# Int8 feed-forward stage: input clamp on GpSimd, residual add on VectorE, part of the integer conversion on ScalarE

## The diff under test

In the first pass, GpSimd subtracts the rounding constant and takes the minimum with 127 in place, then takes the maximum with -128 and writes bf16 `q`; VectorE's clamp, ScalarE's conversion and the buffer `y_int` go. In the second pass ScalarE converts blocks 0 and 1 of the six to bf16, VectorE shifts the other four and clamps all six from both sides; the residual add moves from GpSimd to VectorE, behind the scaling of both halves. The loops of GpSimd's first pass and of ScalarE's second pass are written out in full.

```diff
--- before.py
+++ after.py
@@ -1880,7 +1880,6 @@
 
         flat = m.c_sb[:].rearrange("p t d -> p (t d)")
         scaled = flat[:, 0:4 * D].rearrange("p (u k d) -> p u k d", u=2, d=D)
-        y_int = sb("y_int", [P, TB * D])
         q = sb("q", [P, TB, D], BF16)
         qT = sb("qT", [P, 2, DC, S], BF16)
         silu = sb("silu", [P, RING, S])
@@ -1905,11 +1904,13 @@
         turned, stored = m.sem("d_turned"), m.sem("d_stored")
         products, silus, hidden, maxed = m.sem("d_products"), m.sem("d_silus"), m.sem("d_hidden"), m.sem("d_maxed")
         h_rounded, h_clamped, h_shifted = m.sem("h_rounded"), m.sem("h_clamped"), m.sem("h_shifted")
+        act_shifted = m.sem("h_act_shifted")
         down, outs, added, written = m.sem("d_down"), m.sem("d_outs"), m.sem("d_added"), m.sem("d_written")
         block = ctx.enter_context(nc.Block())
         out_dram = out.rearrange("b (t p) d -> b p t d", p=P)
         SIZES = [P] * (IB - 1) + [INNER - (IB - 1) * P]
         PARTS = ((P, 0, IB - 1), (SIZES[-1], IB - 1, IB))
+        ACT_SHIFTS = 2
         IN_SCALES, H_SCALES = 4, 7
 
         def part(ap, rows, lo, hi, t):
@@ -1937,17 +1938,19 @@
             nc.gpsimd.partition_all_reduce(tops[:, 0, 1:2], tops[:, 0, 0:1], P, RED.max).then_inc(spread, 1)
             pool.wait_ge(spread, 1)
 
+            for b in range(B):
+
+                here = y_sb[:, b * TB:(b + 1) * TB, :]
+                pool.wait_ge(rounded, b + 1)
+                nc.gpsimd.tensor_scalar(here, here, -MAGIC, QMAX, ALU.add, ALU.min).then_inc(shifted, 1)
+                pool.wait_ge(shifted, b + 1)
+                wait(pool, turned, DC * b)
+                nc.gpsimd.tensor_scalar(q[:], here, -QMAX - 1, None, ALU.max).then_inc(clamped, 1)
+
             pool.wait_ge(topped, 2)
             nc.gpsimd.partition_all_reduce(tops[:, 1, 1:2], tops[:, 1, 0:1], P, RED.max).then_inc(spread, 1)
             pool.wait_ge(spread, 2)
 
-            def step(t):
-                for half in range(2):
-                    wait(pool, outs, t.times(2, half + 1))
-                    here = m.x_sb[:, bass.ds(t.times(TB, 2 * half), 2), :]
-                    nc.gpsimd.tensor_tensor(here, here, scaled[:, half], ALU.add).then_inc(added, 1)
-
-            steps(pool, step, B, 2, 0, 0)
 
         @block.scalar
         def _(act):
@@ -1962,11 +1965,6 @@
             def round_in(t):
                 here = y_sb[:, bass.ds(t.times(TB), TB), :]
                 nc.scalar.activation(here, here, ACT.Identity, bias=magic[:, 0:1], scale=step_size[:, 0, 1:2]).then_inc(rounded, 1)
-
-            def shift_in(t):
-                wait(act, clamped, t.times(1, 1))
-                wait(act, turned, t.times(DC))
-                nc.scalar.activation(q[:].rearrange("p t d -> p (t d)"), y_int[:], ACT.Identity, bias=magic[:, 1:2]).then_inc(shifted, 1)
 
             def store_in(t):
                 wait(act, products, t.times(IB, -IB))
@@ -1986,8 +1984,6 @@
                         silu_of(t, i)
                     if i == 0 and t.plus(1).inside():
                         round_in(t.plus(1))
-                    if i == 2 and t.plus(1).inside():
-                        shift_in(t.plus(1))
                     if i == 4 and t.plus(1).inside():
                         store_in(t.plus(1))
 
@@ -2000,8 +1996,14 @@
                     nc.scalar.activation(here, here, ACT.Identity, bias=magic[0:rows, 0:1],
                                          scale=step_size[0:rows, 1, 1:2]).then_inc(h_rounded, 1)
 
+                wait(act, down, t.times(2, -2))
+                wait(act, h_rounded, t.times(2, 1))
+                nc.scalar.activation(hq[:, t.slot, 0:ACT_SHIFTS * S], part(h_sb, P, 0, ACT_SHIFTS, t), ACT.Identity,
+                                     bias=magic[:, 1:2]).then_inc(act_shifted, 1)
+
             act.wait_ge(scales, H_SCALES)
-            steps(act, down_step, B, 2, 0, 0)
+            for b in range(B):
+                down_step(Tile(0, b, 2, B))
 
         @block.vector
         def _(dve):
@@ -2022,11 +2024,6 @@
             c.link(nc.vector.tensor_scalar(up_step[:], m.up_scale[:], step_size[:, 0, 0:1], None, ALU.mult))
             assert c.n == IN_SCALES
 
-            def clamp_in(t):
-                wait(dve, rounded, t.times(1, 1))
-                wait(dve, shifted, t.times(1))
-                nc.vector.tensor_scalar(y_int[:].rearrange("p (t d) -> p t d", d=D), y_sb[:, bass.ds(t.times(TB), TB), :], MAGIC + QMAX, MAGIC - QMAX - 1, ALU.min, ALU.max).then_inc(clamped, 1)
-
             def hide(t, i):
                 rows = SIZES[i]
                 wait(dve, silus, t.times(IB, i + 1))
@@ -2041,8 +2038,6 @@
 
             def step(t):
                 for i in range(IB):
-                    if i == 1 and t.plus(1).inside():
-                        clamp_in(t.plus(1))
                     if t.inside():
                         hide(t, i)
                         if i >= 1:
@@ -2066,17 +2061,26 @@
                 nc.vector.tensor_tensor(scaled[:, half], ps_o[half][:].rearrange("p (k d) -> p k d", d=D),
                                         out_step[:].unsqueeze(1).broadcast_to([P, 2, D]), ALU.mult).then_inc(outs, 1)
 
+            def add_out(t, half):
+
+                wait(dve, outs, t.times(2, half + 1))
+                here = m.x_sb[:, bass.ds(t.times(TB, 2 * half), 2), :]
+                nc.vector.tensor_tensor(here, here, scaled[:, half], ALU.add).then_inc(added, 1)
+
             def integers(t):
 
                 wait(dve, down, t.times(2, -2))
                 for n, (rows, lo, hi) in enumerate(PARTS):
+                    lo = max(lo, ACT_SHIFTS)
                     wait(dve, h_rounded, t.times(2, n + 1))
                     nc.vector.tensor_scalar(hq[0:rows, t.slot, lo * S:hi * S], part(h_sb, rows, lo, hi, t), -MAGIC, QMAX,
                                             ALU.add, ALU.min).then_inc(h_shifted, 1)
                 for n, (rows, lo, hi) in enumerate(PARTS):
                     here = hq[0:rows, t.slot, lo * S:hi * S]
+                    if n == 0:
+                        wait(dve, act_shifted, t.times(1, 1))
                     wait(dve, h_shifted, t.times(2, n + 1))
-                    nc.vector.tensor_scalar(here, here, -QMAX - 1, None, ALU.max).then_inc(h_clamped, 1)
+                    nc.vector.tensor_scalar(here, here, QMAX, -QMAX - 1, ALU.min, ALU.max).then_inc(h_clamped, 1)
 
             def down_step(t):
                 if t.inside():
@@ -2084,13 +2088,15 @@
                 if t.plus(-1).inside():
                     for half in range(2):
                         scale_out(t.plus(-1), half)
+                    for half in range(2):
+                        add_out(t.plus(-1), half)
 
             steps(dve, down_step, B, 2, 0, 1)
 
         @block.tensor
         def _(pe):
             def turn(t):
-                wait(pe, shifted, t.times(1, 1))
+                wait(pe, clamped, t.times(1, 1))
                 wait(pe, stored, t.times(DC))
                 for k in range(DC):
                     for i in range(TB):
```

## The computation

```python
QMAX = 127.0
def _act_fake_quant(x, clip_factor):
    scale = sigmoid(clip_factor) * jnp.max(jnp.abs(x)) / QMAX
    return jnp.clip(round(x / scale), -QMAX - 1.0, QMAX) * scale

xq = _act_fake_quant(x, clip_x[0])
gate = jnp.einsum('bsh,ih->bsi', xq, _weight_fake_quant(w_gate))
up = jnp.einsum('bsh,ih->bsi', xq, _weight_fake_quant(w_up))
h = _act_fake_quant(jax.nn.silu(gate) * up, clip_down[0])
ffn = jnp.einsum('bsi,hi->bsh', h, _weight_fake_quant(w_down))
x = x + ffn          # x inside is the layer norm of the outer x
```

## The kernel as it stood

| | before |
|---|---|
| median of three executions | 1087.37 us (1083.07, 1087.55, 1087.37) |
| profiled execution: time, span | 1085.91 us, 1084.2 us |
| first pass of the stage, first rounding to last maximum | 953.0 to 1026.2 us of the span |
| second pass, first rounding to last add | 1027.8 to 1080.6 us of the span |
| busy in 977.7 to 994.0 (two tiles of the first pass) | VectorE 16.30 of 16.30, ScalarE 13.85, TensorE 12.93, GpSimd 0 us |
| busy in 1043 to 1056 (second pass) | VectorE 13.00 of 13.00, ScalarE 9.83, TensorE 8.58, GpSimd 10.24 us |

### Profiler output for the unedited kernel

The page is one execution under the profiler, slowest core; times in us unless marked ns, Lnnn a source line. Parts: engine busy times, 40 slices in busy tenths (PEclk is TensorE's granted clock), DMA queues, the critical chain, the costliest instruction groups (busy, mean ns, idle before and its releaser), DMA issues. The chain is left out here.

```text
span 1084.2 us, 19771 instructions
## 1 busy us (share of the span) xinstructions
PE 838.7 (77%) x6089; PEld 495.4 (46%) x6110; DVE 813.8 (75%) x1506; ACT 657.4 (61%) x1208; POOL 417.9 (39%) x383
## 2 busy tenths in 40 slices
PE   0069999999999984589899869489999997257566
PEld 0025545554554542345555534366666675222233
DVE  4666777777777788368878764738978888869896
ACT  3227787877778764466565354666555557268680
POOL 2644756666576310145445310153333330000056
PEclk9999999999999998699999989589988988579876
DMA  9326343433434300000000020000000000000013
GB/s 313 94 50 161 79 102 85 88 90 82 94 78 104 91 7 1 0 1 2 0 0 1 1 87 7 2 1 2 1 2 0 0 1 1 1 0 0 1 48 108
DMA packets 103493, 48.41 MB, mean 45 GB/s; under 512 B 75384, under 2 KB 98552, under 8 KB 103432
## 3 DMA queue, kind: packets, MB, share of 16 engines
q1 hardware_dynamic: 37384, 43.46, 14.0%
q10 hardware_dynamic: 66048, 4.20, 3.8%
HBM read 34.26 MB, written 12.58 MB: 43 GB/s over the span
## 5 line engine op out<-in xcount | busy, mean ns | idle before, releaser
L573 ACT ACTIVATE probs<-ps_exp,tile_scale 128x512 f32<-128x512 f32 x320 | 210.9, 679 | 82.8 <-PE ps_exp L635 77.7
L380 DVE TENSOR_REDUCE rowmax<-ps_max 128x2 f32<-128x256 f32 (+3 forms) x256 | 201.6, 810 | 27.8 <-PE ps_max L619 27.0
L618 PE MATMUL ps_max<-ks,qs 66*128 66x384 f16 (+3 forms) x512 | 132.6, 314 | 70.8 <-DMA qs<-zeros 38.4
L634 PE MATMUL ps_exp<-qs,ks 66*128 66x384 f16 (+3 forms) x512 | 135.1, 307 | 16.6 <-ACT probs L573 15.8
L1082 POOL TENSOR_TENSOR square<-relu 128x512 f32<-128x512 f32 x64 | 77.0, 1207 | 98.6 <-ACT relu L1050 93.6
L1602 ACT ACTIVATE gate_sb<-c_g,a_t 128x128 f32<-128x128 f32 x256 | 72.9, 369 | 62.0 <-PE c_g L1796 61.7
L619 PE MATMUL ps_max<-mask_qk,ident 128*128 128x128 bf16 x512 | 105.5, 228 | 0.0
L618 PEld LDWEIGHTS ps_max<-ks,qs 66*128 66x128 f16 x512 | 51.1, 101 | 105.5 <-DVE rowmax L380 43.3
L635 PE MATMUL ps_exp<-mask_kq,ident 128*128 128x128 bf16 x512 | 97.3, 222 | 0.0
L634 PEld LDWEIGHTS ps_exp<-qs,ks 66*128 66x128 f16 x512 | 50.4, 98 | 99.0 <-issue 41.0
L648 PE MATMUL ps_out<-probs,vs 128*32 128x512 f32 (+3 forms) x1024 | 89.7, 445 | 3.2 <-ACT probs L573 1.7
(11 more groups left out here) (340 smaller groups left out, 1957.9 us busy)
## 6 DMA issues: line engine op xcount, KB each, us to landing
scratch<-parts SPq DMA_DIRECT2D x128, 64.0 KB, 2.2
qs<-scratch SPq DMA_DIRECT2D x64, 128.0 KB
ks<-scratch SPq DMA_DIRECT2D x64, 128.0 KB
c_sb<-in_ctx SPq DMA_DIRECT2D x8, 512.0 KB, 8.9
x_sb<-in_x SPq DMA_DIRECT2D x8, 512.0 KB, 8.8
vs<-in_ctx ACTq DMA_DIRECT2D x32, 128.0 KB, 3.3
out<-x_sb SPq DMA_DIRECT2D x8, 512.0 KB, 2.9
qs<-maxparts SPq DMA_DIRECT2D x64, 4.0 KB, 1.7
```

Of the source, the lines that this page charges most:

```text
L380: nc.vector.tensor_reduce(rowmax[:, t.slot2, :].rearrange("p (g i) -> p g i", i=QB)[:, 2 * h:2 * h + 2, i], ps_max[n % 2][:, :, 0:P * (i + ...
L573: nc.scalar.activation(probs[:, prob_slot(t, e), :], ps_exp[e % 2][:], ACT.Exp, scale=tile_scale[:, t.slot:t.slot + 1]).then_inc(exp_done, 1)
L618: nc.tensor.matmul(o, qs[:, t.slot, g, P * i:P * (i + 1)], ks[:, t.slot, g, 0:P * (i + 1)], start=True, stop=False)
L634: nc.tensor.matmul(o, ks[:, t.slot, g, P * j:P * (j + 1)], qs[:, t.slot, g, P * j:POS], start=True, stop=False)
```

## On the chip

The kernel now needs 2.8% more time.

The kernel got slower: 1116.66 us (1112.28 to 1116.70) against 1087.16 us, ratio 1.0276 (95% interval 1.0242 to 1.0310). The span of the profiled execution went from 1084.2 to 1115.0 us.

| stretch | before | after | difference |
|---|---|---|---|
| up to the first rounding of the stage | 953.0 us | 951.9 us | -1.1 |
| first pass, first rounding to the reduction of the maxima | 73.2 us | 114.0 us | +40.8 |
| second pass, from there to the end | 58.0 us | 49.1 us | -8.9 |

What follows compares the result with a forecast made beforehand. VectorE was taken to bound both passes of the int8 stage. Savings of 5.5 us in the second pass and 2 us in the first gave 1087.4 - 7.5, about 1080 us, 8 in 10 between 1074 and 1087.

Steps and rivals of the forecast that it cites:

- First pass, VectorE bounds it and loses a clamp of 0.69 us a tile: First pass: VectorE's saving shows only partly, about 0.3 us on each of seven tiles, 2 us.
- GpSimd's passes priced by its copy: First pass: at 0.88 ns an element two passes take about 2.0 us, so rounding to transposing stays about as long.
- Strongest way to be slower: First pass: GpSimd at half the copy's rate, path 2 us longer in seven tiles, about 1096 us; slower given 0.11.
- First tile: Said only of the second pass: the first tile waits about as long as before; no time counted for it.
- Second pass, 5.5 us saved: Second pass: with the adds gone from GpSimd and ScalarE taking two of six blocks, VectorE's tiles shorten, saving 5.5 us.
- 1.2 us on four to five tiles: Second pass: saving per tile, counted on four to five tiles because early ones wait for ScalarE and TensorE; 5.5 us.
- VectorE's tile, forecast at 5.0 us: Second pass: shifts 1.1, clamps 1.0, scalings 1.3, adds 1.3 us plus gaps of some 0.3, where it needed 6.2.

## Review

### Why the prediction was wrong

The prediction was about 1080 us, 7.5 us faster; measured were 1116.66 us, 29.5 us slower. The change had moved the clamp of the inputs from VectorE, and their conversion from ScalarE, to two passes of GpSimd. **The main cause is the length of GpSimd's two passes in a loop that leaves time for one tile only.** They took 6.4 us a tile where the clamp and the conversion before took 1.96 us, and the rounding of the next tile waits, through transpose, store, the products and the silu of the next tile's first block, for them. A tile of the first pass came every 12.7 us instead of 8.0. With the same passes on GpSimd, but the inputs rounded two tiles ahead and two slots for the integers, the kernel took 1080.69 us and a tile came every 7.6 us.

- **First pass, VectorE bounds it and loses a clamp of 0.69 us a tile.** True before the change and true again once the loop was cut: with the rounding two tiles ahead VectorE was busy for 38.73 of 39.00 us, and a tile came every 7.6 us instead of 8.0. In the change as made VectorE was busy for 31.35 of 52.90 us, so its saving was worth nothing.
- **GpSimd's passes priced by its copy, 0.88 ns an element, 2.0 us for both. This is the step that failed.** The copy was of bf16, with no arithmetic. On f32, one operation took 2.77 us for 1024 elements (2.7 ns each) and two took 3.64 us (3.6 ns), the same alone on the first tile (3.67 and 2.79 us) as beside VectorE's work on later ones, and the same for bf16 and f32 output. The trace before held a nearer warning: GpSimd's f32 products of two inputs took 1.21 to 1.27 us for 128 x 512 elements and 3.70 us for 128 x 2048, 1.8 to 2.5 ns an element, by which two passes are 3.7 to 5.1 us. The Trainium skill, GPSIMD Engine Reference, section 4.1 Engine selection, calls GpSimd's one-input element work roughly line-rate. For this chip's `tensor_scalar` the runs disagree, with 2.7 ns an element where VectorE's clamp before took 0.69 us for 1024, 0.67 ns each.
- **Strongest way to be slower: passes at half the copy's rate, 2 us more a tile, about 1096 us.** The mechanism, loop included, was the right one; its size was too small. The two passes were 4.4 us over the forecast, not 2.0. It also charged the longer path in full, where the loop had slack: with one GpSimd pass of 3.63 us in place of the 1.96 us of clamp and conversion, a tile took 8.5 us instead of 8.0.
- **A second cost of the wait that was not foreseen: TensorE's clock.** TensorE was idle for about 4 us a tile until the integers came, and its granted clock over four tiles fell from 1.00 to 0.74. The part of the loop outside GpSimd was 4.60 us in the tile where the clock was 0.91 (1.00 in this part alone) and 6.7 us in tiles with 0.74 (0.61 to 0.64 in this part): some 2 us a tile on top of the passes. With one GpSimd pass a tile instead of two (the maximum with -128 left out) the clock was back at 1.00, the tile at 8.5 us and the kernel at 1086.51 us. The Trainium skill, TensorE: Matmul & The Clock Gate, Part 1, says that a gate sets the clock by how busy TensorE has recently been; the trace agrees, with 0.59 to 0.62 us for a pair of products at the higher of the two levels (2.4 GHz) and 1.06 us at the lower (1.2 GHz).
- **First tile.** The forecast put this at nothing, without a reason. TensorE got its first tile 11.4 us after the rounding instead of 2.0: 6.5 us for the passes and 4.77 us in which GpSimd had not begun, as it started 6.98 us after the all-reduce that gives the scale. The trace before had such a gap in an earlier stage, 6.76 us between an all-reduce (58.00 to 58.40) and GpSimd's next instruction, for which the profile names no other engine. Of the 40.8 us that the first pass lost, the first tile is 9.3 and the longer tiles are the other 31.5 (seven tiles from transpose to transpose took 88.6 us instead of 57.1).
- **Second pass, 5.5 us saved.** Right in its mechanism, too small in its size: the trace shows 8.9 us, and with only the first pass put back (clamp on VectorE, conversion on ScalarE again) the kernel took 1077.38 us against 1085.43, 8 us less. The mis-sized term is 1.2 us on four to five tiles. VectorE's tile, forecast at 5.0 us with 0.3 us of gaps, was 4.54 us, since the records of following instructions overlap instead of leaving gaps (their sum is 4.87). From the second tile to the seventh a tile took 4.54 instead of 5.96 us, 7.1 us over five tiles, and the rest of the pass gave 1.8 more. The shifts and clamps of a tile, 2.88 and 2.09 us beside GpSimd's residual adds, took 1.29 and 1.02 us with the adds gone from GpSimd and two of six blocks shifted by ScalarE; no run separates these two. The Trainium skill, SBUF — State Buffer, section Who interferes with whom, says that VectorE's two-port modes and GpSimd block each other for a whole instruction; the trace agrees, as in the kernel before the shifts and clamps took 1.82 and 1.01 us on the first tile, with GpSimd idle, and 1.06 and 1.08 us more beside its adds.
- **Contention in the first pass** is not the cause: in the kernel before, sixteen such GpSimd passes for which no tile waited left the time at 1085.68 us, ratio 1.0004 (0.9975 to 1.0033).

### What to carry to other kernels

Price a pass on another engine by the nearest row of the same kind (type, arithmetic, number of operations), and where there is none, work out how long it may be: here the loop outside GpSimd took 4.6 us and VectorE's tile 7.6, so anything over about 3 us had to show. Look also for what stands at the start: here the first tile alone cost 9.3 us. An engine with idle time takes work for nothing only if nobody waits for it within the tile; give it a tile of lead (one more slot, an earlier producer) before judging its speed. Even with that lead the move of the clamp and the conversion did not pay here: the kernel took 1080.69 us with it and 1077.38 us with both left on VectorE and ScalarE. Two halves of a change are worth separating: here one cost 41 us and the other gained 8.

### What was not expected of the hardware

- GpSimd began its next ordinary instruction 6.7 to 7.1 us after the all-reduce of the input's maximum ended, in all five kernels that gave it one within that time, also where the pass waited for no other engine (7.11 us) and where a small pass of the same kind had run before the all-reduce (6.87 us). Ahead of the all-reduce itself it stood idle for 5.7 to 5.9 us, the last 2.3 of them after its input was there (949.44 to 951.71 before). Both gaps begin with two records of GpSimd's sequencer named MODIFY_POOL_CONFIG (944.8 and 950.9 in the changed kernel). In the kernel before, where no other GpSimd instruction stood between this all-reduce and the next, the next had no such records and began 0.2 us after its input. So in these traces the time goes with the change between the all-reduce and other instructions, both ways, though not for every kind: early in the kernel before a memset followed an all-reduce without a gap (10.37). The Trainium skill, GPSIMD Engine Reference, section 2.1 Instruction dispatch, gives the first call to freshly loaded code of GpSimd as about 6 us without an instruction in the profile; the gaps are of that size, and that loading is what fills them is not shown here.
- A second operation in GpSimd's `tensor_scalar` added 0.87 us to 2.77 us for 1024 elements; on VectorE the clamp with two operations took 1.02 us for its two parts, as with one (1.01 us).
